# The last query tile of a two-layer attention kernel, computed with its queries on the partitions

**Profiler page.** The page is one execution under the profiler, slowest core; times in us unless marked ns, Lnnn a source line. Parts: engine busy times, 40 slices in busy tenths (PEclk is TensorE's granted clock), DMA queues, the critical chain, the costliest instruction groups (busy, mean ns, idle before and its releaser), DMA issues.

```text
span 281.3 us, 4513 instructions
## 1 busy us (share of the span) xinstructions
PE 277.0 (98%) x1575; PEld 236.0 (84%) x1575; DVE 228.8 (81%) x422; ACT 178.2 (63%) x331; POOL 83.3 (30%) x131
## 2 busy tenths in 40 slices
PE   8999999999999999999999999999999999999995
PEld 8788888888888888887888888888888888888894
DVE  1899978798887998988887998869688687869962
ACT  3698666756856765675656847467566657566641
POOL 1878406705265055801102015410100101010000
PEclk9999999999999999999999999999999999999999
DMA  6211221110010100102010010111202121011212
GB/s 177 47 40 26 51 36 41 38 35 5 0 41 0 37 4 0 39 2 37 0 40 0 4 34 3 36 41 24 52 0 40 38 40 39 10 27 40 57 31 64
DMA packets 12613, 8.97 MB, mean 32 GB/s; under 512 B 2672, under 2 KB 11632, under 8 KB 12592
## 3 DMA queue, kind: packets, MB, share of 16 engines
q0 software_dynamic: 1680, 3.96, 6.7%
q1 hardware_dynamic: 10480, 4.66, 6.1%
q10 hardware_dynamic: 432, 0.07, 0.1%
HBM read 6.56 MB, written 2.13 MB: 31 GB/s over the span
## 4 chain that ended last, share of the span: by engine, by line
PE 98%; ACT 0%; issue 0%; DVE 0%
PE scores L982 32%; PE y L1025 31%; PE pT L1000 20%; PE aux L945 4%; PE aux L929 3%; PE aux L924 2%; PE aux L860 1%; PE scores L950 1%; PE scores L1025 1%; PE aux L854 1%; PE pT L854 0%; PE aux L917 0%; PE aux L889 0%; ACT o_tok L579 0%; PE pT L945 0%; PE y L945 0%
## 5 line engine op out<-in xcount | busy, mean ns | idle before, releaser
L806 DVE TENSOR_SCALAR_CACHE_REDUCE nscores<-scores,c_all 128x1024 f32<-128x1024 f32 x64 | 82.0, 1281 | 23.3 <-PE scores L982 22.9
L634 ACT ACTIVATE pT_hi<-pT 128x512 fp32r<-128x512 f32 x128 | 69.3, 595 | 25.3 <-PE pT L1000 24.4
L820 DVE TENSOR_TENSOR pT_lo<-pT,pT_hi 128x512 fp32r<-128x512 f32 x128 | 81.9, 682 | 2.8 <-ACT pT_hi L634 2.6
L640 ACT ACTIVATE probs<-nscores,neg_max 128x1024 f32<-128x1024 f32 x64 | 74.0, 1156 | 1.6 <-DVE nscores L806 1.4
L1000 PE MATMUL pT<-ident,probs 128*128 128x128 f32 x512 | 66.7, 273 | 0.0
L1000 PEld LDWEIGHTS pT<-ident,probs 128*128 128x128 f32 x512 | 59.0, 142 | 5.6 <-issue 0.6
L1025 PE MATMUL y<-pT_hi,v_hi 128*128 128x512 f32 (+1 forms) x128 | 54.5, 426 | 0.0
L982 PE MATMUL scores<-r_hi,q_hi 128*128 128x512 f32 x128 | 51.7, 404 | 0.0
L982 PE MATMUL scores<-r_lo,q_hi 128*128 128x512 f32 x128 | 50.7, 396 | 0.0
L982 PE MATMUL scores<-r_hi,q_lo 128*128 128x512 f32 x128 | 50.2, 394 | 0.0
L1025 PE MATMUL y<-pT_lo,v_hi 128*128 128x512 f32 (+1 forms) x128 | 49.5, 386 | 0.0
(11 more groups left out here) (161 smaller groups left out, 290.5 us busy)
## 6 DMA issues: line engine op xcount, KB each, us to landing
inv_all<-inv_rows POOLq DMA_DIRECT2D x15, 256.0 KB, 4.2
x_in<-in_x_dram SPq DMA_DIRECT2D x8, 256.0 KB, 3.2
out_dram<-o_tok SPq DMA_DIRECT2D x7, 256.0 KB, 2.4
out_dram<-o_tok SPq DMA_DIRECT2D x2, 128.0 KB, 1.8
inv_rows<-inv_sum POOLq DMA_DIRECT2D x15, 2.0 KB, 8.3
w_in<-in_L_conv_w_qkv_dram SPq DMA_DIRECT2D x1, 192.0 KB, 3.1
w_in<-in_L_conv_wq_dram ACTq DMA_DIRECT2D x1, 64.0 KB, 2.8
w_in<-in_L_conv_wk_dram SPq DMA_DIRECT2D x1, 64.0 KB, 3.0
```

What stands on the lines that cost most here:

```text
L634: nc.scalar.activation(pT_hi[g % 2][:, PER * half:PER * (half + 1), P * q:P * (q + 1)], pT[half][:], ACT.Copy).then_inc(pT_hi_ready[half], 1)
L640: nc.scalar.activation(probs[n % PBUFS][:], nscores[n % 2][:], ACT.Exp, scale=-1.0, bias=neg_max[:, n:n + 1], accum_out=row_sum[:, n:n + 1 ...
L806: nc.vector.tensor_scalar(nscores[n % 2][:], scores[n % 2][:], c_all[:, n:n + 1], None, ALU.subtract, ALU.min, accum_out=neg_max[:, n:n + ...
L820: nc.vector.tensor_tensor(pT_lo[g % 2][:, rows, cols], pT[half][:], pT_hi[g % 2][:, rows, cols].bitcast(F32), ALU.subtract).then_inc(pT_lo ...
```

**Old kernel.**

- Median of 3 runs: 282.74 us (282.65 to 283.03)
- Profiled execution, own time: 283.09 us
- Span in its trace: 281.3 us, 4513 instructions
- TensorE (PE) busy: 277.0 us, 98% of the span
- VectorE (DVE) busy: 228.8 us, 81%
- ScalarE (ACT) busy: 178.2 us, 63%
- GpSimd (POOL) busy: 83.3 us, 30%
- Chain that ended last, by engine: PE 98%
- Granted TensorE clock: 1.000

**Reference program.**

```python
# layer 0 (c = 128 channels)
q, k, v = x @ wq + bq, x @ wk + bk, x @ wv + bv
attn = softmax(q @ k.T * c ** -0.5)          # per image, 1024 x 1024
x = (attn @ v) @ wp + bp + x
# layer 1
h = group_norm(x, gamma, beta)               # 32 groups
q, v, k = split(h @ w_qkv + b_qkv, 3)
x = softmax(scale * q @ k.T) @ v @ w_out + b_out + x
```

**Change tried.** The last four tiles become a group of three (tiles 60 to 62) and a single tile (63). The products of the group ahead (tiles 56 to 59) are spread over three slots in place of two, and those of the group of three over slots 65 and 66. Tile 63 is multiplied the other way round: pT_hi and pT_lo are stationary, and the values stream. The buffers v_hi and v_lo become the halves of one buffer, so that one product of 256 columns gives the terms of v_hi and v_lo side by side; eight more products of 128 columns add the pT_lo term. The sums of tile 63 lie with the queries on the partitions, as the output does. Its probabilities are not scaled before the transposes; the reciprocal of the row sum is applied by three VectorE steps that also add the residual. For this, GpSimd adds the bias to tile 63's residual, and TensorE transposes it in slot 60 and ScalarE copies it to rest_tok. The last store writes one tile.

The diff, without the declarations of semaphores and blank lines:

```diff
--- before.py
+++ after.py
@@ -67,20 +67,25 @@
-    groups = [(m, PER) for m in range(0, SLOTS - PER, PER)] + [(SLOTS - PER, PER // 2), (SLOTS - PER // 2, PER // 2)]
+    groups = [(m, PER) for m in range(0, SLOTS - PER, PER)] + [(SLOTS - PER, PER - 1), (SLOTS - 1, 1)]
     pv_at, finish_at = {}, []
-    for g, (m, tiles) in enumerate(groups):
+    for g, (m, tiles) in enumerate(groups[:-1]):
         start = m + tiles + LAG
         if g < len(groups) - 3:
             cuts = [0, 2, 4, 6, 8]
         else:
-            cuts, start = {-3: ([0, 3, 8], start), -2: ([0, 4, 8], SLOTS), -1: ([0, 8], SLOTS + 2)}[g - len(groups)]
+            cuts, start = {-3: ([0, 2, 5, 8], start), -2: ([0, 4, 8], SLOTS + 1)}[g - len(groups)]
         for i in range(len(cuts) - 1):
             pv_at[start + i] = (g, range(cuts[i], cuts[i + 1]))
         finish_at.append(start + len(cuts) - 1)
     group_at = {n: g for g, n in enumerate(finish_at)}
     FIRST_GROUPS = B * CHUNKS
-    END = finish_at[-1] + 1
+    LAST = len(groups) - 1
+    LAST_HI = finish_at[LAST - 1]
+    LAST_LO = LAST_HI + 1
+    END = LAST_LO + 1
     V_STEP = P + 2
     LATE = len(groups) - 2
...
@@ -149,6 +154,7 @@
     for l, (transposed_at, folded_at) in enumerate([(3, TILES + 1), (2 * TILES + 1, 2 * TILES + 4)]):
         put(transposed_at, 0, "wvT", l, 0)
         put(folded_at, 0, "wvp", l, 0)
+    put((STAGES - 1) * TILES + 4, 0, "rest", 0, 0)
     for g, n in enumerate(finish_at):
         if g < FIRST_GROUPS:
             put(n, 1, "z", g, 0)
...
@@ -230,8 +236,8 @@
         q_hi = sb("q_hi", [P, N], F32R)
         q_lo = sb("q_lo", [P, N], F32R)
-        v_hi = [sb(f"v_hi{j}", [P, TILES, P], F32R) for j in range(2)]
-        v_lo = [sb(f"v_lo{j}", [P, TILES, P], F32R) for j in range(2)]
+        v_both = [sb(f"v{j}", [P, 2, TILES, P], F32R) for j in range(2)]
+        v_hi, v_lo = ([v[:, i] for v in v_both] for i in range(2))
         probs = [sb(f"probs{i}", [P, N]) for i in range(PBUFS)]
         nscores = [sb(f"nscores{i}", [P, N]) for i in range(2)]
...
@@ -253,6 +259,10 @@
                                                "rstd_sq", "newton", "gn_a", "gn_ma", "gn_b"))
         guess = sb("guess", [P, PAIR], I32)
+        rest = sb("rest", [P, P])
+        rest_tok = sb("rest_tok", [P, P])
+        o_part = [sb(f"o_part{i}", [P, P]) for i in range(2)]
+        o_last = sb("o_last", [P, 1, P])
         o_tok = [sb(f"o_tok{i}", [P, PER, P]) for i in range(2)]
         scores = [ps(f"scores{i}", [P, N]) for i in range(2)]
...
@@ -278,7 +288,12 @@
         def sums(g):
             w = groups[g][1] * P
-            return scores[0][:, :w] if g == len(groups) - 1 else y[:, :w]
+            return scores[1][:, :w] if g == LAST - 1 else y[:, :w]
+        last_hi = scores[0][:, :2 * P]
+        last_lo = scores[0][:, COLS:COLS + P]
         x_ready = [[sem(f"x_ready{b}_{c}") for c in range(CHUNKS)] for b in range(B)]
         q_in = sem("q_in")
...
@@ -412,8 +433,11 @@
                 sp.wait_ge(*freed(("o", g, 0)))
                 sp.dma_start(out_tok[s % B, :, cols.start // P:cols.stop // P, :], o_tok[i % 2][:, :w // P, :]
                              ).then_inc(o_sent[i % 2], 16)
+            sp.wait_ge(o_last_ready, 1)
+            sp.dma_start(out_tok[B - 1, :, TILES - 1:, :], o_last[:]).then_inc(o_last_sent, 16)
             for i in range(2):
                 sp.wait_ge(o_sent[i], 16 * len(outs[i::2]))
+            sp.wait_ge(o_last_sent, 16)
         VP_DMAS, LAYER1_DMAS = 2 + 2, 2 + 4 + 1 + 2
...
@@ -540,6 +564,11 @@
                     pool.wait_ge(v_hi_ready, s * CHUNKS + c + 1)
                     nc.gpsimd.tensor_tensor(v_lo[s % 2][:, rows, :], x_in[s % 2][:, rows, :],
                                             v_hi[s % 2][:, rows, :].bitcast(F32), ALU.subtract).then_inc(v_lo_ready, 1)
+                if n == (STAGES - 1) * TILES + 1:
+                    pool.wait_ge(*summed(FIRST_GROUPS - 1))
+                    pool.wait_ge(*freed(("bias", B // PAIR - 1, 0)))
+                    nc.gpsimd.tensor_scalar(rest[:], r[B - 1][:, N - P:], vb[B // PAIR - 1][:, PAIR - 1:PAIR], None,
+                                            ALU.add).then_inc(rest_ready, 1)
                 if n in closed_at:
                     g = closed_at[n]
                     pool.wait_ge(inv_ready, g + 1)
...
@@ -577,6 +606,8 @@
                     if i >= 2:
                         act.wait_ge(o_sent[i % 2], 16 * (i // 2))
                     nc.scalar.activation(o_tok[i % 2][:, :w, :], tiles[:, :w, :], ACT.Copy).then_inc(freed(use)[0], 1)
+                elif kind == "rest":
+                    nc.scalar.activation(rest_tok[:], tiles[:, 0, :], ACT.Copy).then_inc(freed(use)[0], 1)
                 elif kind == "wvT":
                     nc.scalar.activation(wvT[:], tiles[:, 0, :], ACT.Copy).then_inc(freed(use)[0], 1)
                 elif kind == "wvp":
...
@@ -828,6 +859,7 @@
                     dve.wait_ge(exp_ready, n + 1)
                     nc.vector.reciprocal(inv_sum[:, n:n + 1], row_sum[:, n:n + 1]).then_inc(inv_ready, 1)
+                if LATE_TILES <= n < SLOTS - 1:
                     pr = probs[n % PBUFS]
                     dve.wait_ge(inv_ready, LATE + n + 1 - LATE_TILES)
                     nc.vector.tensor_scalar(pr[:], pr[:], inv_sum[:, n:n + 1], None, ALU.mult).then_inc(probs_ready, 1)
...
@@ -835,6 +867,22 @@
                     sum_products(0, 1)
                 if n - 1 in dots_at:
                     sum_products(*dots_at[n - 1])
+                if n == LAST_HI:
+                    inv = inv_sum[:, SLOTS - 1:]
+                    dve.wait_ge(inv_ready, LATE + PER)
+                    dve.wait_ge(*freed(("rest", 0, 0)))
+                    dve.wait_ge(last_hi_ready, 1)
+                    nc.vector.scalar_tensor_tensor(o_part[0][:], last_hi[:, P:], inv, rest_tok[:], ALU.mult, ALU.add
+                                                   ).then_inc(o_part_ready, 1)
+                    dve.wait_ge(o_part_ready, 1)
+                    nc.vector.scalar_tensor_tensor(o_part[1][:], last_hi[:, :P], inv, o_part[0][:], ALU.mult, ALU.add
+                                                   ).then_inc(o_part_ready, 1)
+                if n == LAST_LO:
+                    dve.wait_ge(o_part_ready, 2)
+                    dve.wait_ge(last_lo_ready, 1)
+                    nc.vector.scalar_tensor_tensor(o_last[:, 0, :], last_lo, inv, o_part[1][:], ALU.mult, ALU.add
+                                                   ).then_inc(o_last_ready, 1)
                 for use, u in uses(n, 1):
                     read_aux(use, u)
...
@@ -858,6 +906,9 @@
                     for i in range(groups[s][1]):
                         a = cols.start + i * P
                         last = nc.tensor.transpose(tiles[:, i, :], r[b][:, a:a + P], ident[:])
+                elif kind == "rest":
+                    pe.wait_ge(rest_ready, 1)
+                    last = nc.tensor.transpose(tiles[:, 0, :], rest[:], ident[:])
                 elif kind == "wvT":
                     if s == 0:
                         pe.wait_ge(vp_in, 16 * VP_DMAS)
...
@@ -986,7 +1037,7 @@
                     make_aux(use, u)
                 m = n - LAG
                 if 0 <= m < SLOTS:
-                    if m < LATE_TILES:
+                    if m < LATE_TILES or m == SLOTS - 1:
                         pe.wait_ge(exp_ready, m + 1)
                     else:
                         pe.wait_ge(probs_ready, m + 1 - LATE_TILES)
...
@@ -1010,8 +1061,10 @@
                             pe.wait_ge(*freed(in_bank["y"][-1]))
                         elif g <= FIRST_GROUPS:
                             pe.wait_ge(y_split, g)
-                        elif g < len(groups) - 1:
+                        elif g < LAST - 1:
                             pe.wait_ge(*scaled(g - 1))
+                        else:
+                            pe.wait_ge(max_ready, SLOTS)
                     terms = ((v_hi, pT_hi), (v_lo, pT_hi), (v_hi, pT_lo))
                     for i in key_tiles:
                         if i % PER == 0:
...
@@ -1027,6 +1080,21 @@
                                                     stop=i == TILES - 1 and e == len(terms) - 1)
                     if key_tiles[-1] == TILES - 1:
                         last.then_inc(y_ready, 1)
+                j, own = (STAGES - 1) % 2, (SLOTS - 1) // PER % 2
+                if n == LAST_HI:
+                    for i in range(TILES):
+                        if i % PER == 0:
+                            pe.wait_ge(pT_lo_ready[i // PER], SLOTS)
+                        last = nc.tensor.matmul(last_hi.rearrange("p (a b) -> p a b", b=P),
+                                                pT_hi[own][:, i, COLS - P:], v_both[j][:, :, i, :],
+                                                start=i == 0, stop=i == TILES - 1)
+                    last.then_inc(last_hi_ready, 1)
+                if n == LAST_LO:
```

(10 more changed lines are left out.)

**Effect.** Run time stayed within half a per cent, down by 0.24%.

The changed kernel takes 282.17 us, the median of 17 runs (281.83 to 282.76), against 283.04 us for the kernel before on the same chip (17 runs, 282.49 to 283.35). The ratio over all runs is 0.9976, with a 95% interval of 0.9969 to 0.9983: about 0.7 us faster (0.5 to 0.9). The two medians alone lie 0.87 us apart. The profiled execution of the changed kernel took 282.76 us, with a span of 281.0 us.

A forecast was written before the change was run, and what follows sets the result against it. The prediction took TensorE to bound the kernel, its chain gapless to the last attention products, with the tail in series. Its terms, -1.15 - 0.2 + 1.1, gave -0.25 us; it predicted 282.4 us, range 281.8 to 282.9.

The forecast's parts named there:

- within 0.2%: Whole kernel: the time stays within 0.2% of the kernel before; chance 0.56, against 0.32 for faster and 0.12 for slower.
- The tail: After the last product: one VectorE step, 0.40 us with hand-overs, replaces 1.55 us of residual, transposes and copy, freeing 1.15 us.
- the smaller store: At the kernel's end: the last store halves to 64 KB, taking 0.2 us off the 2.2 us after its issue.
- The work added to TensorE: On TensorE: uneven products, output transposes, the residual's early transpose and extra switches add 1.1 us in sum.
- Residual's early transpose: On TensorE: transposing the last tile's residual early adds 0.11 us.
- Output transposes of the group of three: On TensorE ahead of the narrow products: three output transposes add 0.33 us; before, the like ran beside VectorE's step.
- Products of uneven width: Last tiles' products: total columns unchanged, but eight products of 128 columns cost as much as 256-column ones, 0.45 us too much.
- Switches between transposes and products: On TensorE: two more switches, at the group ahead cut in three and the last eight products, cost 0.1 us each.
- The narrow products: Tile 63's eight 128-column products: no quicker than 0.118 us each at 256 columns; a little more gain if at half price.
- The way to slower that was feared: Group ahead in three: TensorE reaches tile 62's transposes during tile 61's split, waits some 0.8 us in two places, giving 283.3 us.

**Why the direction was right, and where the sum was off.**

**What made the kernel faster.** The change shortens the serial tail behind the last product. Before, 1.55 us lay between the end of TensorE's last product and the end of the copy that the last store waits for: VectorE's residual step (0.48 us), two transposes and a ScalarE copy (0.38). With the queries of the last tile on the partitions, its sums lie as the output does, and a single VectorE step of 0.35 us leads to the store: 0.44 us with the hand-overs. That saves 1.11 us, and behind the last store, halved to 64 KB, the span ends about 0.2 us sooner. TensorE pays 0.71 us of it back: from the start of tile 60's scores to the end of the last product it takes 26.60 us in place of 25.89. About 0.6 us remain in the trace, and the times say the same (ratio 0.9976, 0.9969 to 0.9983, some 0.7 us). The regrouping is not the cause: put in alone, with the last tile in the old orientation, it made the kernel slower (284.07 us against 282.83). With the same groups of tiles, the two orientations thus lie 0.7% apart (ratios 1.0046 and 0.9976).

**The forecast.** It was 282.4 us from a kernel of 282.74; its sum took 0.25 us off, the figure itself 0.34, with "within 0.2%" as the likeliest case. Measured were 282.17 us against 283.04 in the same timing, about 0.24% faster. The direction and the range held. The likeliest case did not by the measured ratio, though its interval reaches down to 0.17%, and the 0.25 us of the sum are less than half of the gain that came.

**The tail and the store: right in size, with one step misread.** 1.15 us were forecast for the tail and 1.11 were measured, by the last product's end (277.50 and 278.53) and the end of the step before the last store (279.05 and 278.97). For the smaller store 0.2 was forecast and about 0.2 measured. The forecast took the old tail as VectorE's step, transposes and copy, one behind the other, with the transposes of the group ahead running beside VectorE's step at no cost. The chain of waits of the kernel before runs another way at its end:

```profile
277.50 0.23 PE aux L860 x2
...
277.76 0.39 ACT o_tok L579
...
278.19 0.45 PE aux L860 x2
...
278.67 0.38 ACT o_tok L579
```

And the list of what TensorE waited for there has one row:

```profile
PE aux L860 <- ACT o_tok L579: 0.5, 1, 0.5
```

The last transposes waited for ScalarE to copy the group ahead out of the one bank that all output transposes share. VectorE's step had ended at 278.02, 0.17 us before they began. So up to 0.17 of the 1.11 us is this queue at the shared bank, which a second bank might have removed in the old orientation too; that was not run. In the kernel with the regrouping alone the same wait is longer: VectorE ends at 278.99, and the transposes begin at 279.53. That is up to 0.5 us, less than the 0.9 to 1.7 us by which the times made that kernel slower.

**The work added to TensorE: the mis-sized term.** 1.1 us were forecast and 0.71 measured, and this makes up the miss of the gain. By its parts:

| Part | Forecast us | Measured us | From |
|---|---|---|---|
| Residual's early transpose | 0.11 | 0.11 | its piece on the chain |
| Output transposes of the group of three | 0.33 | 0.38 | its piece on the chain |
| Products of uneven width | 0.45 | 0.29 | 2.08 + 2.08 + 0.94 + 0.86 against 1.42 + 1.42 + 2.83 |
| Switches between transposes and products | 0.2 | 0.09 | group ahead 1.45 + 2.08 + 2.08 against 2.14 + 3.45; tile 62's transposes 0.94 against 0.87 |
| A wait for a bank that goes away | not seen | -0.17 | 1.59 against 1.42 |

The uneven widths were mis-sized in two ways. The forecast priced a product of 128 columns like one of 256, at 0.118 us, from two at the kernel's start that stand 0.14 us apart; in a stream they go at 0.107 each. (The eight were put at 0.45 us, where 8 x 0.06 is 0.48.) And at 384 columns a product takes 0.173, which is less per column than 0.118 at 256, so the group of three gives back some 0.09 us over its 24 products.

No row stood behind the 0.1 us put for each switch. The group ahead cut in three costs 0.02 us. The other 0.07 lies in the transposes of tile 62. When TensorE comes to them, at 267.70, VectorE is still splitting tile 61 (266.81 to 268.09), and a weight load stands 0.2 us there. Whether the 0.07 us is a wait for this split or a switch was not tested.

The Trainium skill, page "TensorE: Matmul & The Clock Gate", section "LDWEIGHTS (loading the stationary operand)", says that a weight load takes about its columns divided by 1.2 nanoseconds; for 128 columns that gives an estimate of 107 ns. The spacing of the narrow products fits it, 0.86 us / 8 = 0.107 us. But the trace's row of each of these loads is 0.19 us long and overlaps its neighbours, so no run here shows that the load sets the spacing.

**The wait that was overlooked.** The forecast took TensorE's chain to run without a gap up to the last products. But before, the first product of the last group but one had to wait until VectorE had read the bank y of the group ahead:

```profile
269.52 0.69 DVE L763 TENSOR_TENSOR normed<-y,inv_all 128x512 f32<-128x512 f32 x1 [0.64 <-PE y L1025]
...
270.26 0.39 PE L1025 MATMUL y<-pT_hi,v_hi 128*128 128x256 f32 x1
```

VectorE's read ends at 270.21, and the product starts at 270.26. The list of waits shows nothing here, since TensorE's row of the transposes ahead (269.32, 1.03 us) runs over it. On the chain it shows only as twelve products of 1.59 us beside twelve equal ones of 1.42. The change sums its group of three in a free bank. In the kernel before, that free bank alone let the first product start while VectorE was still reading (269.71 against 269.80). It brought the twelve products to 1.42 us, and the time from the start of tile 60's scores to the end of the last copy from 27.44 to 27.28 us. The kernel's time, 282.66 us against 282.83, is too close to tell by itself (ratio 0.9997, 0.9988 to 1.0007).

The Trainium skill, page "Perfetto Trace Analysis", section "Tensor Engine Instruction (MATMUL, LD_WEIGHTS)", says that the profiler estimates the end of a TensorE instruction and doesn't observe it. The trace agrees so far as it shows the 0.17 us inside busy rows and in no wait.

**The narrow products.** The forecast that products of 128 columns are hardly cheaper than those of 256 was right in kind. With the changed kernel's eight products of 256 columns, both parts of the values side by side, taken as sixteen of 128 columns, they took 1.73 us in place of 0.94, and the kernel's time went back to that of before (ratio 1.0008, 0.9998 to 1.0018). From the start of tile 60's scores to the last VectorE step that kernel took 0.77 us longer, more than the 0.6 us that the change gains in the trace. So here the new orientation pays only with the values side by side.

**The way to slower that was feared.** The forecast named the cut of the group ahead into three pieces as the thing that could bring TensorE too early to its transposes, with 0.8 us of waits. It was the other way round. In three pieces TensorE's products and transposes have no listed wait there, and tile 62's transposes are stretched by 0.07 us. With that group put back to two pieces, the changed kernel waited 0.8 us for VectorE's residual of the group ahead, its time from tile 60's scores to the last VectorE step grew by 1.18 us, and it took 283.29 us against 282.83 for the kernel before.

**What to carry to other kernels.**

Where one engine bounds a kernel to its last product, look at what follows that product in series: a change of orientation of the last tile alone can turn residual, transpose, copy and store into one step and a store, if whatever doesn't depend on the product is prepared ahead. Price what the bounding engine pays for it, and keep float32r products at 256 columns or more: sixteen of 128 columns cost 0.79 us more here than eight of 256 with the same work. Read the old tail by what released each of its steps: here a copy through a shared bank, and not VectorE's step, held the last transposes. And compare equal pieces of the chain with each other: twelve products at 1.59 us beside twelve at 1.42 can be a wait that the list of waits does not show; here an experiment settled that it was.

**What the runs showed of the hardware.**

- In steady streams float32r products with 128x128 stationary take 0.107 to 0.109 us at 128 columns, 0.118 at 256, 0.173 at 384 and 0.23 at 512, at a granted clock of 0.999 to 1.000. From 256 to 128 columns almost nothing is gained.
- The time from the end of the last engine step to the span's end fell from some 2.2 to some 2.0 us when the last store went from 128 to 64 KB, so halving the store took off a tenth of it.
- The first scores began between 8.12 and 8.77 us in the six traces, whose programs for TensorE are alike up to there, and the three kernels built on the old one and the three built on the changed one overlap in that (8.12 to 8.56 and 8.24 to 8.77). Traces of a change at the end of a program have to be compared from a mark close to it.
